# Slice, window and expert stages of an audio tower: products on VectorE, GpSimd left with the masked keys

## The chip, the cores and the metric
The kernel runs on one core of a Trainium2 chip. The metric is the device time of one execution in microseconds, the median over runs. A TensorE clock of 1.00 in the views is 2.4 GHz, 0.50 is 1.2 GHz.

## The reference
Sixteen sequences of 255 tokens and 64 channels pass five blocks: a tokenizer, then a monotonic attention, a slice attention ("ffn" in the names), a windowed attention and a mixture of experts, each added to h after a layer norm. Cut to the three that are touched:
```python
# slice attention, G=64 slices, H=8 heads
slice_weights = softmax((x_mid @ W_slice + b_slice) / temp)
slice_token = einsum('bhnc,bhng->bhgc', fx_mid, slice_weights) / (slice_weights.sum(2)[..., None] + 1e-05)
attn = softmax(q @ k.T * SCALE); out_x = (attn @ v) spread back by slice_weights; out = out_x @ W_out + b_out
# windowed attention, windows of 64 tokens
attn = softmax(q @ k.T * SCALE + rel_bias); out = (attn @ v) @ w_proj.T + b_proj
# experts, 2 of 8 by router logits
out = tokens + sum_e combine[:, e] * (gelu(tokens @ w1[e] + b1[e]) @ w2[e] + b2[e])
```

## The kernel before
All of h stays in SBUF as two tiles of 128 rows for each of 16 sequences. A stage is a `pipeline`: every engine runs its own `step(b)` for b from -ahead to 15+behind, and in one step works on several sequences at once (b+2, b+1, b, b-1, b-2). The order within each engine is written by hand in `step`; engines meet only through semaphores, one for each named signal (`after(engine, "wn", b)` waits until the weights of sequence b are there). Every engine takes its instructions strictly in the order written. All tiles are double buffered by b's parity, so `after(..., b, 2)` waits until the reader two sequences ago is done.

Slice stage (lines 1022 to 1320). VectorE takes the maximum of the logits and subtracts it (`less_top`), ScalarE takes Exp, VectorE sums and inverts (`weight_sums`), and GpSimd multiplies the weights by the inverse (L1214). TensorE transposes the weights (L1081) and multiplies them with the normalised rows, whose column 65 is all ones, so that the sum over tokens comes along (L1087, 16 products of 65 columns). VectorE divides (`slice_means`, L1260 to L1262), TensorE transposes the result (L1097), ScalarE copies it to stT. Two sets of eight products follow (`mix`), then the scores, a softmax over slices on VectorE and ScalarE (`attention`), the attended values, and the output rows, which `added` adds to h after a bias addition (L1292). `measured` takes the moments for the next layer norm, and `normalised` (helper lines L381 and L384) prepares the sequence two ahead.

Window stage (1323 to 1581). TensorE makes Q, K and V (`qkv`); VectorE copies Q and V (`keep_q` L1512, `keep_v` L1524), ScalarE copies K, and GpSimd spreads K over the heads with a mask (L1486, Kd). Scores get their bias and maximum on VectorE (L1532, L1536), GpSimd subtracts the maximum (L1491), ScalarE takes Exp.

Expert stage (1583 on). The combine weights, in three bf16 parts, are transposed to cTh, 24 rows. Products of cTh with `expand` spread them (L1660), and others with b2_parts add the bias (L1672); both contract over 24 rows. VectorE multiplies the spread weights in (L1773). Before the loop, TensorE runs 16 filling products (L220), VectorE prepares b2_parts and expand.

## Time and profile before
| | us |
|---|---|
| median of 3 runs (1032.94 to 1035.11) | 1033.95 |
| the profiled execution | 1037.84 |
| its span | 1036.1 |
| PE busy | 790.9 (76%) |
| DVE busy | 776.0 (75%) |
| ACT busy | 525.7 (51%) |
| POOL busy | 112.8 (11%) |
| mean granted TensorE clock | 0.857 |

Busy time is summed over instructions; the span runs from the first to the last of them. PE is TensorE, DVE VectorE, ACT ScalarE, POOL GpSimd. The slice stage runs from about 523 to 742, the window stage from 746 to 896, the expert stage from 900 to the end. A turn is one `step` of the pipeline, read as the time from one start of a line to its next start.

### The profile page before, as it was taken

The page shows a single profiled execution, that of the slowest core. Times are in us where ns is not written, and L with a number is a line of the kernel's source. Part 1 is how long each engine was busy: PE and PEld are TensorE (multiplying, and loading weights), DVE is VectorE, ACT ScalarE, POOL GpSimd, SP SyncE. Part 2 cuts the span into 40 slices and gives each one's busy share as a digit, 9 for nine tenths or more (in the row PEclk, how much of TensorE's full clock was granted, in tenths as well). Part 3 has the DMA queues.
Part 4 walks back from the last instruction along what each step waited for, and adds up shares of the span by engine and source line. Part 5 has one row for each costly group of instructions (what it writes and reads, how often), then busy time and mean ns, then how long its engine had stood idle before and what let it go on. Part 6 is the DMA issues. An engine that isn't in the chain of part 4 may idle for free. (4 is left out here: it accounts for less than half of the span.)

```text
span 1036.1 us, 18652 instructions
## 1 busy us (share of the span) xinstructions
PE 790.9 (76%) x5658; PEld 648.8 (63%) x5670; DVE 776.0 (75%) x2476; ACT 525.7 (51%) x1196; POOL 112.8 (11%) x96
## 2 busy tenths in 40 slices
PE   8888536766767677676448899998678787599997
PEld 5776435656766667665327777777445565477776
DVE  5777667989988999873558888888378888556563
ACT  2555377888988899874014333334133343233222
POOL 2111000000000000000001121111054444000000
PEclk8999867988898988988569999999789898778777
DMA  4313000000000000000000000000000000000001
GB/s 138 112 37 153 6 5 3 7 7 7 5 5 5 8 7 6 3 6 1 1 1 1 1 0 0 0 0 1 1 1 0 0 0 2 0 1 1 0 0 41
DMA packets 54328, 14.86 MB, mean 14 GB/s; under 512 B 51088, under 2 KB 53264, under 8 KB 53392
## 3 DMA queue, kind: packets, MB, share of 16 engines
q1 hardware_dynamic: 54288, 14.37, 5.7%
q8 instruction: 20, 0.33, 0.1%
q14 instruction: 20, 0.16, 0.1%
HBM read 6.89 MB, written 1.05 MB: 8 GB/s over the span
## 5 line engine op out<-in xcount | busy, mean ns | idle before, releaser
L717 PE MATMUL psum<-QK,Qd 128*128 (+12 forms) x512 | 100.6, 355 | 57.0 <-DVE top L878 54.8
L717 PEld LDWEIGHTS psum<-QK,Qd 128*128 128x128 f32 x512 | 95.1, 234 | 68.3 <-DVE top L878 41.8
L745 PE MATMUL psum<-PT,Vm 128*128 128x128 f32 (+1 forms) x512 | 101.1, 352 | 9.3 <-issue 7.1
L1214 POOL TENSOR_TENSOR Wn<-Wn,winv 128x1024 f32<-128x1024 f32 x16 | 32.0, 2002 | 574.9 <-DVE winv L1252 574.9
L790 ACT ACTIVATE Ex<-S,top 128x256 f32<-128x256 f32 (+15 forms) x256 | 81.9, 396 | 23.5 <-DVE top L878 23.4
L878 DVE CUSTOM_DVE_ANT_0 S<-psum,causal 128x256 f32<-128x256 f32 (+15 forms) x256 | 61.4, 296 | 42.5 <-PE psum L717 37.0
L745 PEld LDWEIGHTS psum<-PT,Vm 128*128 128x128 f32 x512 | 80.9, 207 | 16.0 <-issue 10.2
L800 ACT ACTIVATE Ex<-Ex,scale 128x256 f32<-128x256 f32 (+15 forms) x256 | 78.1, 398 | 11.3 <-DVE Ex L897 11.3
L887 DVE TENSOR_TENSOR_SCAN Ex<-tables_sb,Ex 128x2176 f32<-128x2176 f32 x16 | 75.0, 4685 | 5.4 <-ACT Ex L790 5.4
L729 PE MATMUL psum<-W,S 128*128 128x128 f32 x384 | 58.8, 314 | 5.3 <-ACT PT L833 2.9
L729 PEld LDWEIGHTS psum<-W,S 128*128 128x128 f32 x384 | 53.7, 167 | 7.1 <-issue 3.1
L220 PE MATMUL psum<-fill_x,fill_w 128*128 128x512 bf16 x140 | 49.5, 436 | 9.5 <-PEq L179 7.3
L1387 PE MATMUL psum<-Kd,Qw 128*128 128x512 f32 x64 | 42.7, 803 | 17.7 <-DVE Qw L1512 11.3
L755 PE MATMUL psum<-out_wb,oT 128*128 128x64 f32 x64 | 13.6, 351 | 54.7 <-DVE oT L934 54.7
L833 ACT ACTIVATE PT<-psum 128x1024 f32<-128x1024 f32 x48 | 48.0, 1016 | 3.0 <-PE psum L729 2.6
L1652 PE MATMUL psum<-moe_xT,W 128*128 128x256 f32 x128 | 48.7, 551 | 0.0
L755 PEld LDWEIGHTS psum<-out_wb,oT 128*128 128x128 f32 x64 | 11.6, 256 | 57.8 <-issue 57.8
L905 DVE SCALAR_TENSOR_TENSOR Z<-Ex,S 128x1088 f32<-128x1088 f32 x32 | 39.7, 1278 | 4.1 <-ACT Ex L808 4.1
L1486 POOL TENSOR_TENSOR Kd<-Kw,W 128x1024 f32<-128x1024 f32 x16 | 30.5, 1909 | 92.5 <-ACT Kw L1457 92.5
L1652 PEld LDWEIGHTS psum<-moe_xT,W 128*128 128x128 f32 x128 | 35.3, 288 | 7.7
L908 DVE TENSOR_REDUCE least<-Z 128x68 f32<-128x1088 f32 x32 | 39.4, 1270 | 0.0
L1475 ACT ACTIVATE Aw<-Aw 128x1024 f32<-128x1024 f32 x16 | 16.9, 1056 | 43.0 <-POOL Aw L1491 43.0
(287 smaller groups left out, 1836.4 us busy)
## 6 DMA issues: line engine op xcount, KB each, us to landing
tables_sb<-tables SPq DMA_DIRECT2D x1, 2176.0 KB, 8.5
chunks<-x_chunks SPq DMA_DIRECT2D x16, 128.5 KB, 2.1
Qd<-S SPq DMA_DIRECT2D x2, 1024.0 KB, 4.9
Vm<-S SPq DMA_DIRECT2D x2, 1024.0 KB, 4.5
Qd<-QK SPq DMA_DIRECT2D x128, 8.0 KB
W<-weights SPq DMA_DIRECT2D x1, 1842.0 KB, 12.6
Vm<-V SPq DMA_DIRECT2D x32, 32.0 KB, 2.3
out<-h_all SPq DMA_DIRECT2D x1, 1024.0 KB, 3.9
```

The source lines that it names most:

```text
L220: nc.tensor.matmul(psum[:, bank, :], fill_w[:], fill_x[:], start=True, stop=True)
L717: last = t_.matmul(psum[:, (u * NB + n) % 2, at:at + SPAN[j]], Qd[:, u, j].rearrange("p h q -> p (h q)"), QK[:, bass.ds(b * ROWS, SPAN[j]) ...
L729: last = t_.transpose(psum[:, 2 + 2 * ((3 * u + c) % 2) + n // 4, (n % 4) * P:(n % 4 + 1) * P], S2[:, at:at + P], ident)
L745: last = t_.matmul(psum[:, 6 + u, kb * P:ROWS], vm[kb], mine, start=(h == 0 and kb == 0), stop=(h == H - 1 and kb == 0), skip_group_check= ...
L790: last = a.activation(Ex[:, u, OFF[j]:OFF[j] + SPAN[j]], S[:, u, OFF[j]:OFF[j] + SPAN[j]], ACT.Exp, bias=top1[:, u, k:k + 1], scale=-1.0)
L800: last = a.activation(at, at, ACT.Ln, scale=scale[:, u, k:k + 1])
L833: a.activation(mine, psum[:, bank:bank + 2, :], ACT.Copy if c == 2 else ACT.Exp, scale=1.0 if c == 2 else -1.0).then_inc(p_ready.sem, 1)
L878: last = v.tensor_tensor_reduce(S[:, u, OFF[j]:OFF[j] + SPAN[j]], psum[:, (u * NB + n) % 2, at:at + SPAN[j]], causal[:, 2 * P - SPAN[j]:], ...
L887: st.link(v.tensor_tensor_scan(Ex[:, u, 0:PACKED][:, ::-1], no_reset[:, ::-1], Ex[:, u, 0:PACKED][:, ::-1], 0.0, ALU.mult, ALU.add))
L905: st.step(v.scalar_tensor_tensor(Z[:, part], Y[:, u, part], 1e-5, S[:, u, part], ALU.max, ALU.mult))
L1387: last = t_.matmul(psum[:, SCORE_BANK + t, :], Qw[:, u, t].rearrange("p n q -> p (n q)"), Kd[:, u, t].rearrange("p h k -> p (h k)"), start ...
L1652: last = t_.matmul(psum[:, HIDDEN_BANK + c // 2, (c % 2) * ROWS:(c % 2 + 1) * ROWS], w("w1", P)[:, c * P:(c + 1) * P], xT[:, u], start=Tru ...
```

## The change
Slice stage: the product with the inverse sum moves from GpSimd to VectorE, right behind the inverse. xn is widened with ones to 128 columns and becomes the stationary operand, so the slice product comes out transposed (2 products of 512 columns for each sequence) with the token sum in 64 rows below; ScalarE makes the inverse by Ln and Exp and also the row of ones-like factors by Identity, VectorE multiplies once into stT, and ST and its transposes are gone. The output bias, an eighth per head, is added to OW. ScalarE copies VO. The order on all engines changes: the input transpose runs two sequences ahead, `measured` a step later, `normalised` before the sums.
Window stage: the subtraction of the maximum moves from GpSimd to VectorE; Q and V copies move to ScalarE; the input transpose gets V's bank and V shares the output's bank, with three waits for it; the output bias becomes a row of the projection.
Expert stage: b2_parts, cTh and expand get 128 rows, rows 24 and up zero, cleared by GpSimd before VectorE's preparation. On ScalarE, a wait for that preparation comes before the loop.
The diff, cut and with its indentation shortened; copies that only move within ScalarE's order are left out in part:
```diff
-            xn = sb(ctx, "ffn_xn", [P, 2, TT, D1])
+            xn = sb(ctx, "ffn_xn", [P, 2, TT, P])
...
-            slice_inv, row_stat = sb(ctx, "slice_inv", [P, 2, HP]), sb(ctx, "row_stat", [P, 2, HP])
-            ST = sb(ctx, "ST", [P, 2, HP, D1])
+            row_stat = sb(ctx, "row_stat", [P, 2, HP])
+            slice_inv = sb(ctx, "slice_inv", [D, 2, H * G])
+            out_b = sb(ctx, "ffn_out_b", [P, D])
...
-    def slices(b, u):
+    def transpose_weights(b, u):
         after(pe, "wn", b)
-        after(pe, "stT_sb", b, 1)
+        after(pe, "wT_sb", b, 1)
         after(pe, "vo_sb", b, 1)
...
         last.then_inc(at["wT"].sem, 1)
-        after(pe, "mixT_sb", b, 1)
-        for hp in range(HP):
-            for t in range(TT):
-                last = t_.matmul(psum[:, SLICE_BANK, hp * D1:(hp + 1) * D1],
-                                 Wn[:, u, t, 2 * hp:2 * hp + 2, :].rearrange("p h g -> p (h g)"),
-                                 xn[:, u, t, :], start=(t == 0), stop=(t == TT - 1))
-        last.then_inc(at["slices"].sem, 1)
-
-    def transpose_slices(b, u):
-        after(pe, "slices_sb", b)
-        after(pe, "wT_sb", b)
...
-        last.then_inc(at["stT"].sem, 1)
+
+    def slices(b, u, t):
+        if t == 0:
+            after(pe, "mixT_sb", b, 1)
+            after(pe, "wn", b)
+        done = t_.matmul(psum[:, SLICE_BANK, :], xn[:, u, t, :], Wn[:, u, t].rearrange("p h g -> p (h g)"),
+                         start=(t == 0), stop=(t == TT - 1))
+        if t == TT - 1:
+            done.then_inc(at["slices"].sem, 1)
 
     def mix(b, u):
         after(pe, "stT_sb", b)
+        after(pe, "stT_one", b)
+        after(pe, "wT_sb", b)
...
     def step(b, u, there):
-        if there(1):
-            transpose_x(b + 1, 1 - u)
         if there(-1):
             scores(b - 1, 1 - u)
         if there(1):
             logits(b + 1, 1 - u)
         if there(0):
-            slices(b, u)
+            transpose_weights(b, u)
         if there(-1):
             transpose_attention(b - 1, 1 - u)
+        if there(0):
+            slices(b, u, 0)
         if there(-1):
             attended(b - 1, 1 - u)
         if there(0):
-            transpose_slices(b, u)
+            slices(b, u, 1)
         if there(-1):
             rows_out(b - 1, 1 - u)
+        if there(2):
+            transpose_x(b + 2, u)
         if there(0):
             mix(b, u)
...
         if there(0):
-            after(act, "stT", b)
+            after(act, "slices", b)
+            after(act, "stT_sb", b, 2)
+            a.activation(slice_inv[:, u], psum[D:P, SLICE_BANK, :], ACT.Ln,
+                         bias=small_eps[D:P, 0:1]).then_inc(at["slice_log"].sem, 1)
+            after(act, "slice_log", b)
+            a.activation(slice_inv[:, u], slice_inv[:, u], ACT.Exp, scale=-1.0).then_inc(at["slice_inv"].sem, 1)
+            after(act, "slice_inv", b)
             after(act, "scores", b, 2)
-            a.activation(stT[0:D1, u].rearrange("p h g -> p (h g)"), psum[0:D1, ST_BANK, :],
-                         ACT.Copy).then_inc(at["stT_sb"].sem, 1)
+            a.activation(stT[D:D1, u].rearrange("p h g -> p (h g)"), slice_inv[0:1, u], ACT.Identity,
+                         bias=1.0, scale=-1e-5).then_inc(at["stT_one"].sem, 1)
+        if there(2):
...
+            after(act, "vo", b)
+            after(act, "ow", b, 2)
+            a.activation(VO[0:G, u].rearrange("p h g -> p (h g)"), psum[0:G, VO_BANK, :],
+                         ACT.Copy).then_inc(at["vo_sb"].sem, 1)
...
-    def step(b, u, there):
-        if there(1):
-            after(pool, "winv", b + 1)
-            wn = Wn[:, 1 - u].rearrange("p t h g -> p (t h) g")
-            nc.gpsimd.tensor_tensor(
-                wn, wn, bcast(winv[:, 1 - u].rearrange("p t h -> p (t h)")[:, :, None], [P, TT * H, G]),
-                ALU.mult).then_inc(at["wn"].sem, 1)
-    pipeline(pool, step, 2, 1)
...
+    v.tensor_scalar(out_b[:], w("fout_b"), 1.0 / H, None, ALU.mult)
...
-        st = Steps(dve, sum_steps, 2, b)
+        st = Steps(dve, sum_steps, 3, b)
...
-        v.tensor_tensor(winv[:, u], winv[:, u], bcast(w("pad_mask")[:, :, None], [P, TT, H]),
-                        ALU.mult).then_inc(at["winv"].sem, 1)
+        st.link(v.tensor_tensor(winv[:, u], winv[:, u], bcast(w("pad_mask")[:, :, None], [P, TT, H]), ALU.mult))
+        wn = Wn[:, u].rearrange("p t h g -> p (t h) g")
+        v.tensor_tensor(wn, wn, bcast(wi[:, :, None], [P, TT * H, G]), ALU.mult).then_inc(at["wn"].sem, 1)
 
     def slice_means(b, u):
-        st = Steps(dve, mean_steps, 2, b)
-        after(dve, "slices", b)
-        after(dve, "stT", b, 2)
-        sl = psum[:, SLICE_BANK, 0:HP * D1].rearrange("p (h d) -> p h d", h=HP)
-        st.link(v.tensor_scalar(slice_inv[:, u], sl[:, :, D], 1e-5, None, ALU.add))
-        st.link(v.reciprocal(slice_inv[:, u], slice_inv[:, u]))
-        v.tensor_tensor(ST[:, u], sl, bcast(slice_inv[:, u, :, None], [P, HP, D1]),
-                        ALU.mult).then_inc(at["slices_sb"].sem, 1)
-
-    def keep_vo(b, u):
-        after(dve, "vo", b)
-        after(dve, "ow", b, 2)
-        v.tensor_copy(VO[0:G, u].rearrange("p h g -> p (h g)"), psum[0:G, VO_BANK, :]).then_inc(at["vo_sb"].sem, 1)
...
-        v.tensor_copy(OW[:, u].rearrange("p h g -> p (h g)"), psum[:, SCORE_BANK, 0:HP * D]).then_inc(at["ow_sb"].sem, 1)
+        v.tensor_tensor(OW[:, u], psum[:, SCORE_BANK, 0:HP * D].rearrange("p (h g) -> p h g", h=HP),
+                        bcast(out_b[:, None, :], [P, HP, D]), ALU.add).then_inc(at["ow_sb"].sem, 1)
 
     def added(b, u):
-        st = Steps(dve, row_steps, 1, b)
-        st.link(v.tensor_tensor(seq_rows(h_all, b), seq_rows(h_all, b),
-                                bcast(w("fout_b")[:, None, :], [P, TT, D]), ALU.add))
         after(dve, "rows", b)
...
+        if there(-1):
+            keep_ow(b - 1, 1 - u)
+        if there(-2):
+            measured(b - 2, u)
+        if there(2):
+            normalised(b + 2, u)
         if there(0):
             slice_means(b, u)
-        if there(-1):
-            keep_ow(b - 1, 1 - u)
         if there(1):
             weight_sums(b + 1, 1 - u)
-        if there(2):
-            normalised(b + 2, u)
         if there(-1):
             added(b - 1, 1 - u)
-        if there(-1):
-            measured(b - 1, 1 - u)
-        if there(0):
-            keep_vo(b, u)
-    pipeline(dve, step, 2, 1)
+    pipeline(dve, step, 2, 2)
...
-            V_BANK, QK_BANK, SCORE_BANK, AT_BANK, HEAD_BANK, ROW_BANK = 0, 1, 2, 4, 6, 7
-            X_BANK, X_AT = HEAD_BANK, TT * D
+            proj_w = sb(ctx, "proj_w", [P, D])
+            X_BANK, QK_BANK, SCORE_BANK, AT_BANK, HEAD_BANK, ROW_BANK = 0, 1, 2, 4, 6, 7
+            V_AT = ROWS + TT * D
...
-    def qkv(b, u):
+    def qkv(b, u, outputs_there):
         after(pe, "xT_sb", b)
         after(pe, "q_sb", b, 1)
         after(pe, "k_sb", b, 1)
         after(pe, "v_sb", b, 1)
...
-        for t in range(TT):
-            last = t_.matmul(psum[:, V_BANK, t * D:(t + 1) * D],
+        if outputs_there:
+            after(pe, "oT_sb", b, 3)
+        for t in range(TT):
+            last = t_.matmul(psum[:, ROW_BANK, V_AT + t * D:V_AT + (t + 1) * D],
                              xT[:, u, t * P:(t + 1) * P], w("a_v", P), start=True, stop=True)
         last.then_inc(at["qkv"].sem, 1)
...
+        if values_there:
+            after(pe, "v_sb", b + 2)
...
-                             w("a_proj", P), start=True, stop=True)
+                             proj_w[:], start=True, stop=True)
...
         if there(1):
-            qkv(b + 1, 1 - u)
-        if there(-2):
-            transpose_heads(b - 2, u)
+            qkv(b + 1, 1 - u, there(-2))
+        if there(-1):
+            transpose_attention(b - 1, 1 - u)
         if there(2):
-            transpose_x(b + 2, u, there(-2))
-        if there(-1):
-            transpose_attention(b - 1, 1 - u)
+            transpose_x(b + 2, u)
         if there(-2):
             rows_out(b - 2, u)
         if there(-1):
-            heads(b - 1, 1 - u, there(2))
-    fill(V_BANK, 16)
-    pe.wait_ge(ready, 1)
+            heads(b - 1, 1 - u)
...
+    def keep_q(b, u):
+        after(act, "scores", b, 2)
+        for odd in range(2):
+            last = a.activation(Qw[odd * D:(odd + 1) * D, u, :, odd, :], psum[0:D, QK_BANK, 0:ROWS]
+                                .rearrange("p (t n k) -> p t n k", t=TT, n=2)[:, :, odd, :],
+                                ACT.Copy, scale=DK ** -0.5)
+        last.then_inc(at["q_sb"].sem, 1)
+
+    def keep_v(b, u, outputs_there):
+        after(act, "heads", b, 2)
+        if outputs_there:
+            after(act, "h_added", b, 3)
+        for odd in range(2):
+            vals = psum[odd * WS:(odd + 1) * WS, ROW_BANK, V_AT:V_AT + TT * D].rearrange(
+                "p (t h s d) -> p t h (s d)", t=TT, h=HP, s=2)
+            for half in range(2):
+                mine = slice(half * DK, (half + 1) * DK)
+                last = a.activation(Vd[half * WS:(half + 1) * WS, u, odd::2, :, mine], vals[:, :, :, mine], ACT.Copy)
+        last.then_inc(at["v_sb"].sem, 1)
+
+    act.wait_ge(ready, 3)
+
     def step(b, u, there):
+        if there(-2):
+            after(act, "oT", b - 2)
+            after(act, "rows", b - 2, 2)
+            a.activation(OnT[0:D, u], psum[0:D, ROW_BANK, 0:ROWS], ACT.Copy).then_inc(at["oT_sb"].sem, 1)
...
+        if there(2):
+            after(act, "xT", b + 2)
+            after(act, "qkv", b + 2, 2)
+            a.activation(xT[0:D, u], psum[0:D, X_BANK, 0:ROWS], ACT.Copy).then_inc(at["xT_sb"].sem, 1)
+        if there(1):
+            keep_q(b + 1, 1 - u)
+            keep_v(b + 1, 1 - u, there(-2))
         if there(0):
             after(act, "shifted", b)
             a.activation(Aw[:, u], Aw[:, u], ACT.Exp).then_inc(at["exped"].sem, 1)
...
-        if there(0):
-            after(pool, "top", b)
-            aw = Aw[:, u].rearrange("p t h k -> p (t h) k")
-            g.tensor_tensor(aw, aw, bcast(wtop[:, u].rearrange("p t h -> p (t h)")[:, :, None], [P, TT * H, WS]),
-                            ALU.subtract).then_inc(at["shifted"].sem, 1)
...
-        v.tensor_reduce(wtop[:, u].rearrange("p t h -> p (t h)"), aw, X, ALU.max).then_inc(at["top"].sem, 1)
+        top = wtop[:, u].rearrange("p t h -> p (t h)")
+        v.tensor_reduce(top, aw, X, ALU.max).then_inc(at["top"].sem, 1)
+        after(dve, "top", b)
+        v.tensor_tensor(aw, aw, bcast(top[:, :, None], [P, TT * H, WS]), ALU.subtract).then_inc(at["shifted"].sem, 1)
...
-        st = Steps(dve, row_steps, 1, b)
-        st.link(v.tensor_tensor(seq_rows(h_all, b), seq_rows(h_all, b),
-                                bcast(w("a_proj_b")[:, None, :], [P, TT, D]), ALU.add))
...
             biased(b, u)
         if there(-1):
             sums(b - 1, 1 - u)
-        if there(1):
-            keep_q(b + 1, 1 - u)
-        if there(-1):
-            scaled_heads(b - 1, 1 - u)
-        if there(1):
-            keep_v(b + 1, 1 - u)
-        if there(3):
-            normalised(b + 3, 1 - u)
         if there(-2):
             added(b - 2, u)
             measured(b - 2, u)
+        if there(-1):
+            scaled_heads(b - 1, 1 - u)
+        if there(3):
+            normalised(b + 3, 1 - u)
     pipeline(dve, step, 3, 2)
...
-            b2_parts = sb(ctx, "b2_parts", [CE, PARTS_OF_C, D], BF16)
+            b2_parts = sb(ctx, "b2_parts", [P, PARTS_OF_C, D], BF16)
+            cTh = sb(ctx, "cTh", [P, 2, ROWS], BF16)
+            expand = sb(ctx, "expand_sb", [P, EP * P], BF16)
...
+@block.gpsimd
+def _(pool):
+    nc.gpsimd.memset(b2_parts[:], 0.0)
+    nc.gpsimd.memset(expand[:], 0.0)
+    nc.gpsimd.memset(cTh[:], 0.0).then_inc(widened, 1)
...
+    dve.wait_ge(widened, 1)
...
```

## Rows read from the trace of the kernel before
**Rows 1.** Stage table: busy us (instructions) per engine, granted clock, DMA share, GB/s.
```profile
560.00:705.00 145.00, 130.88 (x1395) 109.12 (x1396) 127.53 (x286) 55.84 (x84) 22.96 (x12) 1.00 0.00 0
...
760.00:870.00 110.00, 88.50 (x749) 65.62 (x750) 94.20 (x246) 42.29 (x77) 51.63 (x28) 0.89 0.00 0
...
913.00:1024.00 111.00, 106.78 (x606) 83.08 (x604) 64.49 (x306) 35.49 (x105) 0.00 (x0) 0.78 0.00 0
```
**Rows 2.** Time order, slice stage: start, us, engine, line, out<-in, [idle before <-releaser].
```profile
575.41 0.41 DVE L1275 TENSOR_REDUCE row_stat<-psum 128x4 f32<-128x256 f32 x1
...
580.17 0.15 DVE L1260 TENSOR_SCALAR slice_inv<-psum 128x4 f32<-128x4 f32 x1
...
580.91 0.41 DVE L1288 COPY OW<-psum 128x256 f32<-128x256 f32 x1
...
583.17 2.06 POOL L1214 TENSOR_TENSOR Wn<-Wn,winv 128x1024 f32<-128x1024 f32 x1 [10.61 <-DVE winv L1252]
...
583.60 1.77 DVE L384 TENSOR_TENSOR ffn_xn<-ffn_xn,rstd 128x128 f32<-128x128 f32 x1
...
585.29 0.28 DVE L1292 TENSOR_TENSOR h_all<-h_all,W 128x128 f32 x1
...
587.04 0.68 DVE L1268 COPY VO<-psum 64x512 f32<-64x512 f32 x1
...
587.65 0.42 DVE L1275 TENSOR_REDUCE row_stat<-psum 128x4 f32<-128x256 f32 x1
```
**Rows 3.** Tile ffn_xn, the scaling: duration ns min/median/max, first and last start us.
```profile
L384 DVE TENSOR_TENSOR ffn_xn<-ffn_xn,rstd x16: 293/1774/1894, 523.5 to 705.9; 128x128 f32<-128x128 f32 x16
```
**Rows 4.** Time order, slice stage, ScalarE.
```profile
579.27 0.59 ACT L1192 ACTIVATE aT<-psum 64x512 f32<-64x512 f32 x1 [1.15 <-PE psum L1126]
...
580.28 1.06 ACT L1196 ACTIVATE Wn<-Wn 128x1024 f32<-128x1024 f32 x1 [0.42 <-DVE Wn L1242]
```
**Rows 5.** Time order, start of the slice stage.
```profile
528.75 1.23 DVE L1241 TENSOR_REDUCE wtop<-psum 128x16 f32<-128x1024 f32 x1 [4.92 <-PE psum L1071]
...
550.14 0.42 DVE L1275 TENSOR_REDUCE row_stat<-psum 128x4 f32<-128x256 f32 x1 [0.47 <-PE psum L1117]
```
**Rows 6.** Time order, window stage, VectorE and GpSimd.
```profile
812.26 1.22 DVE L1532 TENSOR_TENSOR Aw<-psum,W 128x1024 f32<-128x1024 f32 x1
812.33 1.91 POOL L1486 TENSOR_TENSOR Kd<-Kw,W 128x1024 f32<-128x1024 f32 x1 [3.21 <-ACT Kw L1457]
...
816.08 0.58 DVE L1512 TENSOR_SCALAR Qw<-psum 64x128 f32<-64x128 f32 x2
...
816.90 0.92 DVE L1524 COPY Vd<-psum 64x64 f32<-64x64 f32 x4
...
820.73 1.23 DVE L1532 TENSOR_TENSOR Aw<-psum,W 128x1024 f32<-128x1024 f32 x1 [0.40 <-issue]
```
**Rows 7.** Time order, window stage, V's product and the copies on ScalarE.
```profile
810.94 0.55 PE L1377 MATMUL psum<-W,win_xT 128*128 128x64 f32 x4
...
811.61 0.56 ACT L1457 ACTIVATE Kw<-psum 64x128 f32<-64x128 f32 x2 [1.41 <-PE psum L1377]
...
812.19 0.38 ACT L1463 ACTIVATE OnT<-psum 64x256 f32<-64x256 f32 x1
```
**Rows 8.** Time order, window stage, two starts of the score bias, 13 turns apart.
```profile
771.04 1.22 DVE L1532 TENSOR_TENSOR Aw<-psum,W 128x1024 f32<-128x1024 f32 x1 [0.52 <-PE psum L1387]
...
880.56 1.23 DVE L1532 TENSOR_TENSOR Aw<-psum,W 128x1024 f32<-128x1024 f32 x1 [0.63 <-PE psum L1387]
```
**Rows 9.** Time order, expert stage: filling products, then the weighting at three turns.
```profile
897.84 4.73 PE L220 MATMUL psum<-fill_x,fill_w 128*128 128x512 bf16 x15 [3.68 <-PEq L179]
...
946.52 1.22 DVE L1773 TENSOR_TENSOR Hd<-Hd,psum 128x1024 f32<-128x1024 f32 x1
...
953.69 1.22 DVE L1773 TENSOR_TENSOR Hd<-Hd,psum 128x1024 f32<-128x1024 f32 x1
...
1015.28 1.22 DVE L1773 TENSOR_TENSOR Hd<-Hd,psum 128x1024 f32<-128x1024 f32 x1
```

More of the change, by code:

```diff
@@ L1175, in step @@
                         x, y = 1 - u, 1 - u
-                        if there(1):
-                            after(act, "xT", b + 1)
-                            after(act, "logits", b + 1, 2)
-                            a.activation(xT[0:D, x], psum[0:D, X_BANK, 0:ROWS], ACT.Copy).then_inc(at["xT_sb"].sem, 1)
                         if there(-1):
@@ L1500, in _ @@
                     v.memset(Qw[:], 0.0)
+                    v.memset(proj_w[:], 0.0)
                     v.memset(Vd[:], 0.0).then_inc(ready, 1)
                     dve.wait_ge(ready, 1)
+                    v.memset(OnT[D:D + 1], 1.0).then_inc(ready, 1)
+                    v.tensor_copy(proj_w[0:D], w("a_proj"))
+                    v.tensor_copy(proj_w[D:D + 1], w("a_proj_b")[D:D + 1]).then_inc(ready, 1)
                     def normalised(b, u):
@@ L1506, in normalised @@
                         normed(dve, 1, xn[:, u], b, at["xn"].sem)
-                    def keep_q(b, u):
-                        after(dve, "qkv", b)
-                        after(dve, "scores", b, 2)
-                        for odd in range(2):
-                            last = v.tensor_scalar(Qw[odd * D:(odd + 1) * D, u, :, odd, :], psum[0:D, QK_BANK, 0:ROWS]
-                                                   .rearrange("p (t n k) -> p t n k", t=TT, n=2)[:, :, odd, :],
-                                                   DK ** -0.5, None, ALU.mult)
-                        last.then_inc(at["q_sb"].sem, 1)
-                    def keep_v(b, u):
-                        after(dve, "heads", b, 2)
-                        for odd in range(2):
-                            vals = psum[odd * WS:(odd + 1) * WS, V_BANK, 0:TT * D].rearrange(
-                                "p (t h s d) -> p t h (s d)", t=TT, h=HP, s=2)
-                            for half in range(2):
-                                mine = slice(half * DK, (half + 1) * DK)
-                                last = v.tensor_copy(Vd[half * WS:(half + 1) * WS, u, odd::2, :, mine], vals[:, :, :, mine])
-                        last.then_inc(at["v_sb"].sem, 1)
                     def biased(b, u):
```

79 lines of the change are left out of this document (36 added, 43 removed).

## The prediction
> **What bounds the kernel now.** I read the stage table first, then the order of time inside one turn of each of the three stages. The table [rows 1] gives three steady stretches. In the slice stage (560 to 705) TensorE works 130.9 of 145 us at the full clock of 2.4 GHz (granted 1.00) and VectorE 127.5. In the window stage (760 to 870) VectorE works 94.2 of 110, TensorE 88.5 at 0.89. In the expert stage (913 to 1024) TensorE is busy 106.8 of 111 at a clock of 0.78, so for much of it at 1.2 GHz. Busy shares don't say which engine sets the pace; the turns do. In the slice stage VectorE starts its attention at 575.41 and again at 587.65: 12.24 us, filled without a gap but for one short wait for ScalarE's exponential, while everything it asks for from TensorE is there already [rows 2]. So VectorE's own list is the turn. The same in the window stage: 812.26 to 820.73 with only 0.40 idle [rows 6]. In the expert stage a turn takes 7.17 us (946.52 to 953.69) while the clock is full, but nine turns from 946.52 to 1015.28 take 68.76, or 7.64 each [rows 9]: the difference is paid to the clock.
>
> **Slice stage, one turn.** I take VectorE's list and strike and add.
> - The three slice operations go: from 580.17 to 580.91, 0.74.
> - The bias addition goes, start to start about 0.32 (0.28 and a handoff). So does the copy of VO, 587.04 to 587.65, 0.61. Both have cover elsewhere: the bias rides in OW, and ScalarE, 56 of 145 us busy, takes the copy.
> - The normalisation stops being held up. L384 starts at 583.60 and lasts 1.77 us although it needs 0.29; it ends when GpSimd's product, started at 583.17 and 2.06 long, ends [rows 2]. All 16 turns: least 293 ns, median 1774 [rows 3]. Saved 1.77 less 0.29, 1.48.
> - Added: the product itself, 1024 elements a lane, by the subtraction of the same shape in the window (L1532, 1.23) plus a handoff: 1.26 [rows 6]. One product of 512 elements for the slice means, by the VO copy of that width: 0.65.
> 12.24 - 0.74 - 0.32 - 0.61 - 1.48 + 1.26 + 0.65 = 11.00.
> Next comes what could be late. Slice means now wait for ScalarE: from the turn's start VectorE hands over the shifted logits at 4.83 (attention and maximum untouched: 580.17 less 575.41 and the subtraction's end). Then Exp 1.06, and Ln and Exp of 512 elements, about 0.6 each by L1192 [rows 4], with handoffs of 0.04: ready at 7.25. VectorE would get there at 4.76 + 0.46 + 1.00 + 0.64 = 6.86, so it waits 0.4. That cost is real, and I take a little less, 0.2 to 0.4, as the last additions need no wait for their own result any more: turn 11.2. TensorE: weights' transposes and attention transposes done at about 3.2, aT copied by 3.8, the attended product 4.65 (OW's wait gone), second slice product 5.5, rows 7.3, mix 8.0 to 9.1, mixT 9.75, scores 10.8. It would be ready 0.4 before VectorE. The slice products change from 16 short ones to 2 of 512 columns, about equal in time (logits, the same shape, take 1.98 in two; the short ones 1.9), and four transposes drop off the chain. So 1.0 us a turn. There are 13 turns between the first attention and the last steady one: -13.
> **Its start.** Now the first less_top is at 528.75 and the first attention at 550.14, 21.4 later [rows 5], because the second sequence is normalised behind the sums and is held up there as well. In the new order it is normalised right after less_top, so TensorE has the second logits out by about 536.5 (half clock), less_top of it ends 539, Exp, Ln, Exp 541.4, means 542, mix, mixT, scores 545.2. About 5 us are saved (bounds 3 and 7); preparation adds 0.3 (a wider constant in xn). Slice stage in all: **-18** (bounds -13 and -21).
>
> **Window stage.** VectorE's list loses the Q copies (0.58), the V copies (0.92 and a handoff), the bias (0.32) and gets the score subtraction (1.22): 8.07 - 0.61 - 0.95 - 0.32 + 1.26 = 7.45 [rows 6]. Were that all, 13 turns would gain 8. But GpSimd keeps the masked keys (1.91), which read SBUF, and the subtraction on VectorE now has two SBUF operands, as L384 had where it was held until GpSimd ended; L1532, which reads PSUM and one SBUF operand, ran unhindered at 812.26 beside GpSimd's 812.33 [rows 2, 6]. I follow the cycle from the end of the subtraction's start S: additions end S+2.85; keep_v on ScalarE waits for exactly these and takes four copies, 0.95; Exp behind it 1.06, to S+4.93; OnT 0.38; V's product, which now shares a bank with it, 0.65; Kw 0.56 and handoffs [rows 7]; keys on GpSimd from S+6.8 to S+8.75. VectorE reaches the next subtraction at S+4.93+2.52 = S+7.45, finds GpSimd at work and is held to S+8.75. So the turn is 8.75 at full clock, and V's product and OnT's transpose at half clock add 0.4 in perhaps one turn of four: 8.85. Before it was 8.42: (880.56 - 771.04)/13 [rows 8]. 13 x 0.43 = +5.6. At the ends the shorter subtraction, 1.22 for GpSimd's 1.9, gives back about 1: **+4.6** (bounds -6, if the keys miss the subtraction, and +10).
> The Trainium skill (SBUF — State Buffer, on the shared port pair) says VectorE with two SBUF inputs and GpSimd reading SBUF lock each other out for a whole instruction, and that the one that comes second waits. By that rule the hold can also fall on GpSimd: were the keys to start just after the subtraction, they would wait, and the turn would be nearer 7.7. The rows show VectorE as the one that waits.
>
> **Expert stage.** No instruction is added inside the loop; three bf16 tiles grow from 24 to 128 rows, the rest zeros. The clearing, three GpSimd memsets ahead of VectorE's b2 steps, delays these by at most 1 us, beside 16 filling products on TensorE that hold its first transpose anyway (L220, 4.73 us from 897.84) [rows 9]: 0. If the products that now touch all rows keep the clock up, the turn goes from 7.64 to 7.17, 14 turns: -6.6. If not, 0. For it: the slice stage, whose products span 128 rows (zeros included), never fell in 145 us at no higher a busy share, and this one, with 24-row products, did [rows 1]. I take **-4**, between the two and nearer to the gain.
> The Trainium skill (TensorE: Matmul & The Clock Gate, Part 1) says the clock follows how busy the engine has been; zero rows change neither the count nor the length of products. By it this step is 0 and the sum 1020.5.
>
> **The sum.** -18 + 4.6 - 4 = -17.4. The profiled execution took 1037.84 (span 1036.1), so it would be 1020.4; the median of the runs shown is 1033.95, 3.9 lower, and goes to **1016.5 us**.
>
> **Rivals.**
> 1. The expert stage's clock doesn't move: 1020.5. It speaks for it that TensorE's records there are busy throughout; against it, the slice stage. Chance 0.30.
> 2. The keys miss the subtraction in the window stage (the chain over keep_v is 0.65 us longer than I add up, or alternates): turn about 8.0, -5.5 there in place of +4.6: 1006.5. The margin is 7.45 - 6.8 = 0.65 us on nine handoffs. Chance 0.17.
> 3. Slower: the window stage falls to half clock for long. TensorE has gaps of 1.4 us before the heads' transpose and waits again for OnT; at 1.2 GHz its list (scores 3.6, the rest 2x of 4.2) is 12 us a turn, more than any other. Of these only the V products have a row, 0.55 at full clock [rows 7]; the rest is from the same turns. Each tenth of the stage spent so costs 13 x 0.32 = 4 us; from four tenths more than now it eats the whole gain, and at six tenths the time is 1040. Now the clock is 0.89 [rows 1]. Chance 0.05.
> 4. ScalarE has to load a table between Exp and Ln in the slice stage, so the change doesn't do what it says there: three loads a turn would take the means out of reach and cost over 20 us. The layer statistics run Ln and Exp back to back without one. Chance 0.02.
> The forecast has 0.46.
>
> **Range.** From rival 2 to rival 1 with the bounds of the slice stage: 1004 to 1027. This measurement can tell 0.2%, about 2 us. Faster: the forecast, rivals 1 and 2 and a mild form of 3, 0.94; within 0.2%: a middling 3, 0.02; slower: the rest of 3, and 4, 0.04.
>
> **What would show it.** Slice stage: attention to attention 11.2, L384 at 0.29 everywhere, VectorE waiting some 0.4 for slice_inv, first attention near 545. A turn still at 12 means ScalarE or TensorE took over. Window stage: the subtraction recorded at over 2 us, ending with GpSimd's keys, turns of 8.8; at 1.22 and 7.7 rival 2 holds. Expert stage: granted clock over 0.9 and turns of 7.2, or unchanged 0.78. The prediction is wrong if the slice stage gains under 13 us.

## The result and the profile after

| | before | after |
|---|---|---|
| median of 4 runs each, us | 1034.47 (1032.94 to 1035.11) | 997.18 (996.36 to 998.57) |
| span of the profiled execution | 1036.1 | 996.8 |
| mean granted TensorE clock | 0.857 | 0.880 |

The ratio is 0.9643 (95% interval 0.9626 to 0.966): 37.3 us are gone, where 17.4 were forecast. The new time lies below the range. I date each stage by its first instruction, the variance step at L203, and so the two spans divide like this:

| | before | after | difference | forecast |
|---|---|---|---|---|
| slice stage | 241.8 | 220.9 | -20.9 | -18 |
| window stage | 153.7 | 159.0 | +5.3 | +4.6 |
| expert stage | 140.1 | 118.5 | -21.6 | -4 |

The rest, 2 us, lies ahead of the slice stage, where the code is the same. So two stages went about as forecast and the third went far outside its bounds. The stage table of the kernel after (busy us and instructions of TensorE, its weight loads, VectorE, ScalarE, GpSimd; then the granted clock), which answers to [rows 1]:
```profile
560.00:705.00 145.00, 136.71 (x1336) 100.20 (x1335) 119.93 (x274) 84.63 (x131) 0.00 (x0) 1.00 0.00 0
740.00:850.00 110.00, 88.68 (x715) 63.33 (x713) 97.11 (x165) 56.47 (x148) 25.55 (x13) 0.90 0.00 0
895.00:985.00 90.00, 73.97 (x600) 64.97 (x598) 64.61 (x306) 34.97 (x103) 0.00 (x0) 1.00 0.00 1
```
The third line is the surprise. Before, TensorE was busy 96% of the expert stage at a clock of 0.78; now it is busy 82% of it at 1.00.

**Slice stage.** VectorE in time order through one turn, kernel after; it answers to [rows 2]. The third row from the end is the product that came from GpSimd:
```profile
601.17 1.22 DVE L1241 TENSOR_REDUCE wtop<-psum 128x16 f32<-128x1024 f32 x1
...
605.56 0.29 DVE L384 TENSOR_TENSOR ffn_xn<-ffn_xn,rstd 128x128 f32<-128x128 f32 x1
606.14 0.68 DVE L1259 TENSOR_TENSOR stT<-psum,slice_inv 64x512 f32<-64x512 f32 x1 [0.28 <-ACT slice_inv L1198]
...
608.48 1.22 DVE L1254 TENSOR_TENSOR Wn<-Wn,winv 128x1024 f32<-128x1024 f32 x1
...
611.17 0.42 DVE L1272 TENSOR_REDUCE row_stat<-A 128x4 f32<-128x256 f32 x1 [0.48 <-ACT A L1177]
...
612.18 1.22 DVE L1241 TENSOR_REDUCE wtop<-psum 128x16 f32<-128x1024 f32 x1
```
A turn takes 11.01 us. The scaling at L384 is free: over all 16 turns it takes, in ns, at the least, in the median and at the most (compare [rows 3])
```profile
L384 DVE TENSOR_TENSOR ffn_xn<-ffn_xn,rstd x16: 291/292/293, 521.8 to 682.6; 128x128 f32<-128x128 f32 x16
```
VectorE waits 0.28 for ScalarE's inverse. The first attention starts at 543.71, 45.3 after the stage's first instruction; before it was 49.7.

**Window stage.** The subtraction and the masked keys of the kernel after: first VectorE, then GpSimd, in time order, and below them the durations over all 16 turns:
```profile
796.35 1.23 DVE L1533 TENSOR_TENSOR Aw<-Aw,win_top 128x1024 f32<-128x1024 f32 x1
...
804.36 2.51 DVE L1533 TENSOR_TENSOR Aw<-Aw,win_top 128x1024 f32<-128x1024 f32 x1
...
796.66 2.68 POOL L1500 TENSOR_TENSOR Kd<-Kw,W 128x1024 f32<-128x1024 f32 x1 [8.74 <-ACT Kw L1472]
803.88 1.91 POOL L1500 TENSOR_TENSOR Kd<-Kw,W 128x1024 f32<-128x1024 f32 x1 [4.54 <-ACT Kw L1472]
...
L1533 DVE TENSOR_TENSOR Aw<-Aw,win_top x16: 1224/2216/2657, 736.6 to 863.8; 128x1024 f32<-128x1024 f32 x16
...
L1500 POOL TENSOR_TENSOR Kd<-Kw,W x16: 1905/1906/2885, 728.5 to 856.2; 128x1024 f32<-128x1024 f32 x16
```
At 804.36 GpSimd was there first and the subtraction lasts 2.51 in place of 1.22. At 796.35 VectorE was first by 0.31, and there the keys last 2.68 in place of 1.91. Score bias to score bias, 13 turns go from 748.21 to 861.25, 8.70 each, where it was 8.42 [rows 8].
The Trainium skill (SBUF — State Buffer, Who interferes with whom) gives both directions: issue order decides which of the two is blocked. The trace agrees, with these two pairs.

**Expert stage.** The weighting starts at 903.55 and, twelve turns on, at 979.93: 6.37 us a turn. Before, a turn was 7.64 in the mean [rows 9]. The shortest turn that the prediction read, 7.17, was not at full clock: its granted clock was 0.88. Turns at 1.00 are found in the kernels further down with fewer than 128 rows in these tiles; the first turn of the stage takes 6.94 there and 6.21 in the kernel after. In order: the turn of 7.17, then first turns, with 24 rows (slice stage alone) and with 128 (the kernel after), then one later turn with 64 rows, where the kernel after takes 6.31. After the length come the busy times, and the granted clock is the third number from the end:
```profile
946.52:953.69 7.17, 7.17 (x46) 5.87 (x45) 4.58 (x23) 2.35 (x7) 0.00 (x0) 0.88 0.00 0
888.99:895.93 6.94, 6.80 (x47) 5.46 (x47) 4.28 (x23) 2.30 (x7) 0.00 (x0) 1.00 0.00 0
897.34:903.55 6.21, 6.06 (x47) 5.36 (x47) 4.28 (x22) 2.29 (x7) 0.00 (x0) 1.00 0.00 0
948.12:955.16 7.04, 5.81 (x43) 4.61 (x42) 4.56 (x23) 2.35 (x7) 0.00 (x0) 1.00 0.00 0
```
So at full clock a turn with narrow tiles is 0.73 longer than with 128 rows, and the clock is the rest of the difference in the mean. TensorE in time order through the same products, at full clock in both; first the kernel before:
```profile
948.64 0.38 PE L1629 MATMUL psum<-W,moe_xn 128*64 128x128 f32 x2
948.96 0.60 PE L1660 MATMUL psum<-cTh,expand_sb 24*128 24x256 bf16 x4
949.49 1.10 PE L1669 MATMUL psum<-W,Hd 128*128 128x64 f32 x8
950.53 0.26 PE L1672 MATMUL psum<-b_parts,cTh 24*128 24x64 bf16 x3
950.72 1.10 PE L1669 MATMUL psum<-W,Hd 128*128 128x64 f32 x8
951.75 0.26 PE L1672 MATMUL psum<-b_parts,cTh 24*128 24x64 bf16 x3
951.94 0.61 PE L1636 MATMUL psum<-W,moe_xT 128*128 128x8 f32 x4
```
and the kernel after:
```profile
931.10 0.38 PE L1619 MATMUL psum<-W,moe_xn 128*64 128x128 f32 x2 [1.26 <-DVE moe_xn L384]
931.32 0.60 PE L1650 MATMUL psum<-cTh,expand_sb 128*128 128x256 bf16 x4
931.75 1.00 PE L1659 MATMUL psum<-W,Hd 128*128 128x64 f32 x8
932.59 0.25 PE L1662 MATMUL psum<-b_parts,cTh 128*128 128x64 bf16 x3
932.68 1.08 PE L1659 MATMUL psum<-W,Hd 128*128 128x64 f32 x8
933.60 0.25 PE L1662 MATMUL psum<-b_parts,cTh 128*128 128x64 bf16 x3
933.69 0.59 PE L1626 MATMUL psum<-W,moe_xT 128*128 128x8 f32 x4
```
Read the starts, not the durations. Transpose to logits took 3.30 us and takes 2.59. Every group that stands next to a 24-row group starts late: the spreading 0.32 after the transposes' start against 0.22, the next products 0.53 against 0.43, the two b2 groups' successors 0.19 against 0.09. The b2 groups themselves start 1.04 and 1.03 after the products ahead of them, against 0.84 and 0.92, so the first of them is 0.20 late and the second 0.11. There are six such meetings of 24 and 128 rows in a turn: into and out of the spreading, into the b2 products of each tile and out of them.
The Trainium skill (TensorEngine Tiling (Array Packing), Tiling Modes, Key Properties) says "Changing tiling mode (not just tile) drains the TensorE". I had not weighed it. The late starts in the first of these two listings are what such a rule would leave. No row shows the mode that a product ran in, so why TensorE pauses stays open; that it does, and when, is measured.

### The profile page after: what moved, and what is told of

Read it like the earlier page. It is cut to its first block and busy times, and to the rows that moved or that the text cites. A ratio compares the mean times of both kernels' runs of the same rounds, so it can differ in the third digit from the quotient of the medians.

```text
span 996.8 us, 18097 instructions
## 1 busy us (share of the span) xinstructions
PE 751.9 (75%) x5402; PEld 604.4 (61%) x5414; DVE 760.2 (76%) x2337; ACT 575.7 (58%) x1340; POOL 53.5 (5%) x67
## 5 line engine op out<-in xcount | busy, mean ns | idle before, releaser
L717 PE MATMUL psum<-QK,Qd 128*128 (+12 forms) x512 | 103.6, 362 | 54.1 <-DVE top L878 51.9
L717 PEld LDWEIGHTS psum<-QK,Qd 128*128 128x128 f32 x512 | 97.6, 240 | 65.9 <-DVE top L878 39.7
L755 PEld LDWEIGHTS psum<-out_wb,oT 128*128 128x128 f32 x64 | 11.2, 247 | 57.8 <-issue 57.8
L1376 PE MATMUL psum<-Kd,Qw 128*128 128x512 f32 x64 | 36.6, 701 | 5.7 <-POOL Kd L1500 5.7
L897 DVE SCALAR_TENSOR_TENSOR Ex<-Ex,tables_sb 128x2176 f32<-128x2176 f32 x16 | 38.6, 2410 | 0.0
L1139 PEld LDWEIGHTS psum<-OW,WT 128*128 128x128 f32 x256 | 32.6, 200 | 7.9 <-DVE OW L1280 5.6
L921 DVE TENSOR_SCALAR S<-Z,top 128x16 f32<-128x16 f32 (+2 forms) x192 | 36.7, 270 | 0.1
L1072 PE MATMUL psum<-logit_w,ffn_xT 128*128 128x512 f32 x64 | 35.3, 679 | 1.0 <-ACT ffn_xT L1206 1.0
```

The costliest lines, as they stand in the source:

```text
L717: last = t_.matmul(psum[:, (u * NB + n) % 2, at:at + SPAN[j]], Qd[:, u, j].rearrange("p h q -> p (h q)"), QK[:, bass.ds(b * ROWS, SPAN[j]) ...
L897: v.scalar_tensor_tensor(Y[:, u], Y[:, u], 1e-20, distance, ALU.max, ALU.mult).then_inc(y_ready1.sem, 1)
```

## The experiments

**One stage at a time** (before: 1036.19, 13 runs). Each kernel is the kernel before with one stage in its new form. Expert stage alone:
```diff
...
-            cTh = sb(ctx, "cTh", [CE, 2, ROWS], BF16)
-            expand = sb(ctx, "expand_sb", [CE, EP * P], BF16)
+            cTh = sb(ctx, "cTh", [P, 2, ROWS], BF16)
+            expand = sb(ctx, "expand_sb", [P, EP * P], BF16)
...
+                    nc.gpsimd.memset(cTh[:], 0.0).then_inc(widened, 1)
...
```


> The kernel before, with the expert stage alone in its new form (b2_parts, cTh and expand 128 rows high, rows 24 and up zero). Theory A (zero rows do two things: the clock stays at 2.4 GHz, and TensorE no longer pauses where 24-row and 128-row products meet): the expert stage loses 20 to 22 us, the kernel comes to 1013, granted clock 1.00 between 895 and 985, turns of 6.2 to 6.5 us. Theory B (the expert stage's gain in the changed kernel hangs on what the two stages ahead do, through the clock at its start): under 10 us, turns near 7.6.


1011.31 us, ratio 0.9748 (0.9725 to 0.9771). The stage takes 118.1 us in place of 140.1, its turns 6.21 to 6.47 at a granted clock of 1.00. Three widened tiles are worth 24.9 us, by the profiles 22.0 of them in their own stage. So theory B, that the gain hangs on the stages ahead, is refuted.

Slice stage alone:
```diff
-            xn = sb(ctx, "ffn_xn", [P, 2, TT, D1])
+            xn = sb(ctx, "ffn_xn", [P, 2, TT, P])
...
```


> The kernel before, with the slice stage alone in its new form. If the stages are independent: -21 us (turns 11.02 for 12.23, first attention 4 us earlier), so 1013. Rival: part of the 21 us is work put off to the window stage; then that stage, untouched here, is over 1 us longer than before.


1016.22 us, ratio 0.9799 (0.9779 to 0.9819); the stage takes 220.9 us, as in the kernel after. The untouched window stage takes 152.7 us, no longer than before (153.7), so no work was put off to it.

Window stage alone:
```diff
+                        v.tensor_tensor(aw, aw, bcast(top[:, :, None], [P, TT * H, WS]), ALU.subtract).then_inc(at["shifted"].sem, 1)
...
```


> The kernel before, with the window stage alone in its new form. Theory A (the subtraction on VectorE is held by GpSimd's masked keys): +3 to +6 us, so about 1039, subtractions of 2.0 to 2.6 us. Rival: noise of the clock; then no difference that can be measured.


1039.02 us, ratio 1.0025 (1.0012 to 1.0038): 2.8 us longer, a small difference, though the interval leaves 1 out. The stage takes 157.6 us, 3.9 more. The three differences sum to -42.0, the whole change brought -37.3. The window stage in its new form is not the same from profile to profile, 157.6 to 163.7 us over the kernels here that have it (in the old form 152.7 to 153.7). That is room enough for the difference. The kernel before was itself timed several times, beside the new ones, with medians from 1033.94 to 1037.44, which could make up part of it too; no run isolates it.

**How many rows.** The kernel after with 32 rows, then with 64, in the three tiles:
```diff
-            cTh = sb(ctx, "cTh", [P, 2, ROWS], BF16)
+            cTh = sb(ctx, "cTh", [32, 2, ROWS], BF16)
...
```


> The changed kernel with the three expert tiles 32 rows high in place of 128 (24 rows of data as always). Theory A1 (what counts is whether two products next to each other cover the same rows of the array): 32 rows are as bad as 24, turns at full clock 7.1, the kernel at about 1018. Theory A2 (only the fraction of rows counts, for the clock): between, turns a little under 7.6. Theory C (the cost came from a height that is no multiple of 32): turns 6.4, 997.


1022.24 us, ratio 0.9852 (0.9824 to 0.988), turns of 7.05 to 8.03 (one of 8.71), a granted clock of 0.79 between 900 and 1000. As with 24 rows in both.
```diff
-            cTh = sb(ctx, "cTh", [P, 2, ROWS], BF16)
+            cTh = sb(ctx, "cTh", [64, 2, ROWS], BF16)
...
```


> The changed kernel with the three expert tiles 64 rows high (24 rows of data). Theory A1 (any change of the rows that neighbouring products cover makes TensorE pause; only 128 matches the rest): turns at full clock about 7.1, as with 24 and 32 rows, which means the kernel at 1015 to 1022. Theory A2 (the cost falls with the height): full-clock turns of 6.6 to 6.9 and a clock between 0.79 and 1.00, the kernel at 1005 to 1012.


1013.9 us, ratio 0.9774 (0.975 to 0.9797). Its turns at a granted clock of 1.00 take 6.94, 7.04, 7.06 and 6.94, where the kernel after takes 6.21, 6.31, 6.36 and 6.21 in the same places: still 0.70 to 0.73 more, as with 24 rows. The granted clock over the turns is 0.86. The time between products, in time order on TensorE, is that of 24 rows, 0.19 behind the b2 products:
```profile
920.42 1.10 PE L1659 MATMUL psum<-W,Hd 128*128 128x64 f32 x8
921.46 0.26 PE L1662 MATMUL psum<-b_parts,cTh 64*128 64x64 bf16 x3
921.65 1.10 PE L1659 MATMUL psum<-W,Hd 128*128 128x64 f32 x8
```
So the pause isn't in proportion to the rows left out. It is there at 24, 32 and 64, and gone at 128.

**How many meetings.** The kernel after with 24 rows in the b2 products alone, four meetings a turn:
```diff
-                                 last = t_.matmul(psum[:, ROW_BANK, t * D:(t + 1) * D], cTh[:, u, t * P:(t + 1) * P],
-                                                  b2_parts[:, part, :], start=False, stop=(part == PARTS_OF_C - 1))
+                                 last = t_.matmul(psum[:, ROW_BANK, t * D:(t + 1) * D], cTh[0:CE, u, t * P:(t + 1) * P],
+                                                  b2_parts[0:CE, part, :], start=False, stop=(part == PARTS_OF_C - 1))
```


> The changed kernel in which the products with b2_parts read only 24 rows of their 128-row tiles, while those that spread the weights keep 128. By theory A1 four of the six meetings of 24 and 128 rows come back: turns at full clock about 6.9, with half to two thirds of the 0.7 us that 24 rows cost in a turn. For the clock: if it follows the columns that run over few rows, only 384 of 1408 are narrow, and it stays at 1.00 (kernel near 1007); if it follows the pauses, it falls again (near 1012 to 1018).


1006.84 us, ratio 0.9704 (0.9681 to 0.9727); turns 6.74 and 6.90 in alternation from 932 to 980, at a granted clock of 1.00. Two turns before that, 7.71 and 7.66, were at 0.78. TensorE in time order:
```profile
934.95 0.60 PE L1650 MATMUL psum<-cTh,expand_sb 128*128 128x256 bf16 x4
935.38 1.00 PE L1659 MATMUL psum<-W,Hd 128*128 128x64 f32 x8
936.32 0.26 PE L1662 MATMUL psum<-b_parts,cTh 24*128 24x64 bf16 x3
936.51 1.10 PE L1659 MATMUL psum<-W,Hd 128*128 128x64 f32 x8
```
The spreading's successor is back at 0.43, and the pauses stand only around the b2 products: 0.94 from products to b2 against 0.84 in the kernel after, 0.19 against 0.09 behind them. One meeting costs about 0.10.

24 rows in all three tiles as before, but for the second row tile the b2 products come first, so that the two b2 groups stand side by side (four meetings):
```diff
...
+                            mine = products + biases if t == 0 else biases + products
+                            for n, (x, y) in enumerate(mine):
...
```


> The changed kernel with the expert stage in its old 24-row form, but in rows_out the b2 products of the second tile come ahead of its expert products, beside those of the first: four meetings of 24 and 128 rows in a turn in place of six, the same work. Theory A1: full-clock turns fall from 7.1 to about 6.85, the kernel to about 1014. Rival (the cost is in the 24-row products themselves): no difference to 24 rows in the old order, about 1018.


The four times fall apart: 1007.4 and 1012.08 at a mean granted clock of 0.872 and 0.877, 1028.38 and 1030.9 at 0.845. No time is drawn from them; I use the trace of the first. Its first turn, at a granted clock of 1.00:
```profile
893.30:899.99 6.69, 6.55 (x47) 5.33 (x47) 4.28 (x23) 2.30 (x7) 0.00 (x0) 1.00 0.00 0
```
With six meetings and the same operands this turn took 6.94, also at 1.00. A reordering alone takes 0.25 us off a turn. The later turns at 1.00 (6.80, 6.81, 6.69) are 0.24 to 0.25 below those with 64 rows.

The counterpart for the order, 128 rows everywhere with the same reordering:
```diff
...
+                            mine = products + biases if t == 0 else biases + products
...
```


> The kernel after, with 128 rows everywhere, and the order of products in rows_out as in the run with four meetings: for the second tile the b2 products come first. It is that run's counterpart for the order alone. Theory (TensorE pauses only where products over fewer and over 128 rows meet, some 0.1 us each): there are no such meetings here whatever the order, so turns stay at 6.31 and 6.47 and the time at 997 us. Rival (the gain of the order with four meetings came from the order itself): turns fall below 6.2 on average.


998.55 us, ratio 0.9643 (0.9607 to 0.9679), turns of 6.28 and 6.44: 0.03 less than the kernel after. The order by itself gives next to nothing; the meetings do. Turns at a granted clock of 1.00, compared place by place with the kernel after, are 0.42 to 0.43 longer with four meetings (b2 products narrow; 6.63 for 6.21, 6.74 for 6.31) and 0.70 to 0.73 with six. That makes 0.11 to 0.12 for each.

**Window stage: late, or elsewhere.** First the subtraction stays on VectorE but is started later, behind the inverse and the addition of h:
```diff
                         if there(-2):
                             added(b - 2, u)
+                        if there(0):
+                            less_top(b, u)
...
```


> The changed kernel, but in the window stage VectorE does the sums and the addition of the output rows of earlier sequences before it subtracts the maximum, so that GpSimd is done with the masked keys by then. Theory A (VectorE loses 1.2 us a turn to the hold): subtraction back to 1.23 us, turns of 7.5 to 7.8 in place of 8.7, window stage 12 to 16 us shorter, kernel at 983. Rival (the turn is set by the chain V copies, Exp, OnT, V, Kw, keys, which is what made the keys late): turns stay over 8.4 and the time moves to another wait.


978.58 us, ratio 0.9432 (0.941 to 0.9453). The stage takes 138.5 us in place of 159.0. VectorE and GpSimd in time order:
```profile
786.64 1.22 DVE L1531 TENSOR_REDUCE win_top<-Aw 128x16 f32<-128x1024 f32 x1
787.78 1.21 DVE L1543 TENSOR_REDUCE win_inv<-Aw 128x16 f32<-128x1024 f32 x1
789.38 1.22 DVE L1537 TENSOR_TENSOR Aw<-Aw,win_top 128x1024 f32<-128x1024 f32 x1
...
787.27 1.91 POOL L1500 TENSOR_TENSOR Kd<-Kw,W 128x1024 f32<-128x1024 f32 x1 [5.67 <-ACT Kw L1472]
```
The keys now run beside two reductions, which have one SBUF operand, and in this turn neither side is longer than alone (the subtraction's median over all turns is 1.22, its longest 1.95). The subtraction comes when they are done. The turn is 7.20 over 13 turns, where theory A had 7.5 to 7.8.

Then the subtraction goes back to GpSimd, all else as in the kernel after:
```diff
+                        if there(0):
+                            after(pool, "top", b)
...
+                            g.tensor_tensor(aw, aw, bcast(wtop[:, u].rearrange("p t h -> p (t h)")[:, :, None], [P, TT * H, WS]),
+                                            ALU.subtract).then_inc(at["shifted"].sem, 1)
...
```


> The kernel after, with the window stage's subtraction back on GpSimd (behind the maximum, ahead of the masked keys) and all else of the change kept. It takes the pairing of VectorE and GpSimd out of the window stage: GpSimd then has 1.9 us of subtraction and 1.9 us of keys a turn, and VectorE 6.2 us of its own. Theory (the window stage's +5.3 us came only from the subtraction being held behind the masked keys): turns fall from 8.70 to between 7.0 and 7.7, since the chain over keep_v, Exp, OnT and V's product stays, some 15 to 20 us less than the kernel after, 977 to 983 us. Rival (the freed copies and the shared banks of the new form set the turn, wherever the subtraction stands): turns stay above 8.4 and the time at 993 or more. That moving the subtraction late did as well, 978.6, says that a turn of 7.2 is possible in the new form.


969.8 us, ratio 0.9377 (0.9355 to 0.9399), better than either theory's figure. Starts of the score bias 13 turns apart, and two rows of one turn, on VectorE and GpSimd:
```profile
733.09 1.22 DVE L1531 TENSOR_TENSOR Aw<-psum,W 128x1024 f32<-128x1024 f32 x1 [7.43 <-PE psum L1376]
...
785.40 0.90 DVE L163 COPY moments<-win_small 128x4 f32 x1
...
821.03 1.22 DVE L1531 TENSOR_TENSOR Aw<-psum,W 128x1024 f32<-128x1024 f32 x1 [0.19 <-PE psum L1376]
...
784.37 1.90 POOL L1505 TENSOR_TENSOR Aw<-Aw,win_top 128x1024 f32<-128x1024 f32 x1
```
A turn is 6.76 and the stage 132.0 us: 27.0 less than with the subtraction on VectorE, and 21.7 less than in the kernel before. So the window stage's +5.3 was two large effects. The copies moved to ScalarE, the shared banks, the bias as a row and the new order gained about 22 us together; the subtraction's move lost 27. Of these, starting it late on VectorE gave back 20.5 (159.0 to 138.5), the hold with what follows from it; the other 6.5 come with VectorE's longer list. The clock isn't the reason, though it rose as well. From the third turn on, the turns at a granted clock of 1.00 took 6.35 to 7.25 here (all of them) and 7.63 to 9.29 in the kernel after.

**Slice stage: the product.** It goes back to GpSimd, the rest of the new form and VectorE's order stay:
```diff
+                            after(pool, "winv", b + 1)
...
+                            nc.gpsimd.tensor_tensor(
+                                wn, wn, bcast(winv[:, 1 - u].rearrange("p t h -> p (t h)")[:, :, None], [P, TT * H, G]),
+                                ALU.mult).then_inc(at["wn"].sem, 1)
...
```


> The kernel after, with the slice stage's product with the inverse sum back on GpSimd, all else of the change kept, the order of VectorE's list too. Two theories of what paid in the slice stage. One: the product's move to VectorE costs 1.26 us of list and is paid back by the hold that goes (normalisation 1.77 to 0.29); in the new order the normalisation comes over 3 us ahead of the product, so nothing is held any more, and GpSimd could keep it: VectorE's list falls to 9.8 us, TensorE with 10.5 us of 11 busy becomes the bound, the turn is 10.5 to 10.7 and the kernel 991 to 994 us. Rival: the product, now 2.06 us long behind the inverse, meets VectorE's division of the attention (L1274) or TensorE's first slice product; the hold only moves: turn 11.0 to 11.6, kernel 997 to 1005 us.


998.39 us, ratio 0.9654 (0.9633 to 0.9674), not to be told from the kernel after. GpSimd and VectorE in time order:
```profile
607.82 1.90 POOL L1224 TENSOR_TENSOR Wn<-Wn,winv 128x1024 f32<-128x1024 f32 x1 [8.99 <-DVE winv L1263]
...
604.85 0.29 DVE L384 TENSOR_TENSOR ffn_xn<-ffn_xn,rstd 128x128 f32<-128x128 f32 x1
...
608.99 0.42 DVE L1277 TENSOR_REDUCE row_stat<-psum 128x4 f32<-128x256 f32 x1 [1.00 <-PE psum L1114]
```
The scaling stays at 0.29 with the product on GpSimd: it now comes 3 us ahead of it. The turn is 10.90, between the two theories' figures, and VectorE's spared time turns into a wait of 1.00 for TensorE's scores. So the new order is enough to end the hold. Whether the move alone would have ended it in the old order, no run tries.

**Both back on GpSimd**, the two edits above together:
```diff
...
+                            after(pool, "winv", b + 1)
...
+                            after(pool, "top", b)
...
```


> The kernel after with both moved operations back on GpSimd: the slice stage's product with the inverse sum and the window stage's subtraction, each as it stands in the two runs with one of them. Theory (the rest of the new form is what pays, and each place is independent): slice turns of 10.90 as in the run with the product alone, window turns near 6.8 as in the run with the subtraction alone, expert turns of 6.31 and 6.47; 969.8 us with up to 2 us less for the shorter slice turns, 967 to 971. Rival (the two interact, for instance through the clock: VectorE and TensorE wait for each other elsewhere in the slice stage, and the window stage starts at a lower granted clock): 972 to 980.


969.92 us, ratio 0.936 (0.9323 to 0.9397): as the subtraction alone. In its profile slice turns are 10.90 and the window stage 131.1 us, so the two edits leave each other alone. The best forms here take 27 us off the kernel after.

## Why the prediction was wrong, step by step

- **The step that failed is the expert stage's, in its first sentence**: "No instruction is added inside the loop", from which -4 followed, between 0 and -6.6. It priced the padding by the clock alone and took 7.17 us [rows 9] for the turn at full clock in either form, though that turn had a granted clock of 0.88. The turn at full clock is itself 0.73 shorter (7.04 to 6.31), because six pauses of some 0.12 go. The 13 turns from the first weighting on took 99.5 us and take 82.6: of these 16.9 us the pauses are 9.5, a term that the prediction put at nothing, and the clock, which went to 1.00 in all these turns, 7.4. That second term was priced at 6.6 and then halved for doubt. The other 4.7 us of the stage lie ahead of these turns and behind them, and I have not divided them.
- Rival 1, with its chance of 0.30, had the clock unmoved, because zero rows change neither the count nor the length of products. With the expert stage alone changed, 687 products before and after, the granted clock over its turns went from 0.79 to 1.00, so that reading is refuted. The Trainium skill (TensorE: Matmul & The Clock Gate, Part 1) ties the clock to how busy the engine is. The busy share in the records fell from 96 to 82% while the clock rose, but the same products have longer records at the lower clock (L1645, 0.59 us at 945.18 and 0.38 at 952.41 in the kernel before), so the fall is in part an effect of the clock, and these shares neither bear the rule out nor refute it. The ground for the other side, that the slice stage's 128-row products never fell from full clock [rows 1], held.
- What sets the clock is not settled. Granted clocks over the turns were 1.00 with no meeting, 0.96 and 0.87 with four (b2 alone narrow; all narrow, paired), and 0.79, 0.79 and 0.86 with six (24, 32 and 64 rows). The number of meetings isn't all of it: at six, 64 rows gave a higher clock than 32, and so in all four executions of each (mean over the whole kernel 0.868 to 0.877 against 0.855 to 0.859). Whether the pauses count as well is not shown: with 24 rows throughout, four meetings gave 0.87 in the profile, but two of that kernel's four executions had a lower mean clock (0.845) than any of the kernel before.
- **Slice stage**: right in mechanism and near in size, -20.9 for -18. Turn 11.01 for 11.2, wait for ScalarE 0.28 for 0.2 to 0.4, scaling 0.29 everywhere, start -4.3 for -5, product 1.22 for 1.26. TensorE was forecast to be ready 0.4 ahead of VectorE; with the product gone from VectorE's list the turn was 0.12 shorter, so the margin was 0.12. The sum credited 1.48 us for the end of the hold without saying whether the moved product or the new order brings it; with the product back on GpSimd the order alone gives it.
- **Window stage**: right in mechanism, turn 8.70 for 8.85. That the size came so near, +5.3 for +4.6, is in part luck, as kernels with this form of the stage take 157.6 to 163.7 us, 3.9 to 10.0 more than before. Taking the hold away saved 1.5 us a turn (8.70 to 7.20), where the prediction had 1.3 for it. The trace also alternates as rival 2 and the rule beside it allowed: three of the 16 subtractions are at 1.22 to 1.23, and in two of these turns the keys are held, for 2.68 and 2.88. Of rival 3 it shows a trace: one turn of 15 at a granted clock of 0.55, in 9.33 us; over 740 to 850 the clock is 0.90, where it was 0.89. Rival 4's loads are absent; Ln and Exp follow each other within 0.1.
- **The range** had for its lower end rival 2 of the window stage with the slice stage's bound, 1004. The expert stage's own bound was false, and nothing in the range stood for that. Its upper end, by the same sum, is 1020.5 and 5, 1025.5, not 1027.

## What to carry to other kernels

Where TensorE mixes products over fewer rows with products over 128, count the meetings in a turn and price them from the starts of neighbouring groups; padding to 128 rows with zeros, or putting the narrow ones side by side, takes them away. Before moving an element-wise operation between VectorE and GpSimd, ask what the other one runs beside it: here a one-operand reduction beside GpSimd cost nothing, a subtraction of two SBUF operands cost about its whole overlap, and a changed order did what the move was to do. A stage whose total hardly moves can hide two large effects of opposite sign.

## What the runs showed of the hardware that I had not expected

- TensorE starts the next group about 0.10 late at each change between 24, 32 or 64 rows and 128, on either side, at full clock; behind a narrow spreading, the first b2 group was 0.20 late.
- A 128x4 copy on VectorE with one SBUF operand, 0.17 where it ran alone, lasted 0.90 (785.40 to 786.30) beside GpSimd's subtraction, which ended at 786.27. In that kernel (subtraction back on GpSimd) it met the subtraction in 13 of 16 turns and lasted 0.41 to 0.91 in each, to the subtraction's end. So the hold isn't only for two SBUF operands, and this best kernel still pays some of it. The Trainium skill (SBUF — State Buffer, Who interferes with whom) lets plain copies contend in some forms, and reductions never; both agree with the rows shown.
- Widening three tiles to 128 rows took the granted clock of the expert stage's turns from 0.79 to 1.00 at the same count of products.
